# The beginning of a four-layer sequence kernel rewritten, and its output projection moved ahead in the slot

## The chip, the cores and the metric

The kernel runs on one core of a Trainium2 chip. The engines of a core work side by side, each through its own list of instructions in order: TensorE (PE in the profile; its loads of stationary operands stand apart as PEld), VectorE (DVE), ScalarE (ACT), GpSimd (POOL) and SyncE (SP), which here only issues DMA transfers. They wait for each other by semaphores. The metric is the device time of one execution in microseconds; lower is better.

## The reference

`x` is 64 sequences of 64 steps and 256 features; `cond` is 64 x 256. Four residual layers follow each other:

```python
x = x + rnn(x, h0=cond, Wx, Wh, b)          # h = tanh(h @ Wh + x_t @ Wx + b), over the 64 steps
x = x + relay_attention(x, cond, ...)       # 16 heads of 64
x = x + lstm(x, h0=cond, Wx, Wh, b)         # gates i, f, o, g; c = f c + i g; h = o tanh(c)
x = x + rnn(x, h0=cond, ...)

# relay_attention:
q, k = x @ WQ + bq, x @ WK + bk
ak, av = cond @ WK + bk, cond @ WV + bv     # one relay row per sequence
K = [ak, k[t-1], k[t], k[t+1]]              # zero rows before the first and behind the last step
V = [av, k[t-1], k[t], k[t+1]]
out = softmax(q . K / 8) @ V  @ WO + bo
```

All is in float32.

## The kernel before

**Slots.** One Python loop per engine runs over 80 slots. In slot s the first RNN does step s, the keys and queries of the attention lag by 2 and 4 steps (`KEYS`, `SCORES`), the weighing by 6 (`MIX`), the turning of the attention's result by 7 (`TURN`), the output projection by 10 (`OUT`), the LSTM's input gates by 12, the LSTM by 14 and the last RNN by 16. The order on each engine is the order in which the code calls its helpers within a slot; nothing reorders it. Slots 0 to 13 hold only a part of the layers, 16 to 63 all, and the last ones again a part. Weights are loaded and split in the first slots.

**Pairs of steps.** Attention works on pairs of steps: 128 rows are two steps of 64 sequences. Every projection of 1024 columns goes in two halves h of 512, one per slot, so u counts (pair, half). `exact` (L826) makes one float32 product from three passes of operands split into a high and a low part: ScalarE rounds a copy (`split_w`, `split_q`, ...: the `_hi` tiles), VectorE subtracts it from the source (the `_lo` tiles; for queries GpSimd does).

**Keys.** What is projected is x - cond, so that the relay row drops out of the softmax's differences and a step's keys need no bias. `keep_keys` (L439) copies a half from PSUM into a ring, and `move_keys` (L226) has SyncE issue two transfers between the two groups of 64 rows, so that each step sees its neighbours. The zero rows at both ends are here minus the relay's keys (`pad`, L469), written by ScalarE in slots 3 and 65. VectorE multiplies queries by three neighbours (`products`, L652), sums over a head (`sum_products`), and weighs the keys (`weigh`).

**The relay.** `relay_rows` (L818) projects `cond`, present twice over 128 rows, by the key weights in slot 3 and by the value weights in slot 4, two halves each into banks of their own. VectorE adds the bias and makes `relay_k` and `relay_d` (values less keys), 128 x 1024 each. TensorE turns `relay_k` in slot 5, and `project_relay` (L882) multiplies it by the output weights in slot 6: 16 matmuls of 64 columns into the LSTM's bank. ScalarE adds the output bias; GpSimd adds the result to every step (`fold_relay`).

**Output projection.** `project_out(c, h)` (L894) takes four steps at a time: in slots 4c + 10 and 4c + 11, for one half each, 8 tiles by 3 passes of 256 columns. It stands last but the next slot's RNN inputs, behind `turn_att`, `project_gates` and `turn_lstm`. `att_hi` and `att_lo` have two buffers for c. VectorE adds the result in `add_attention` (L694).

**LSTM.** `project_gates` (L846) computes input gates for a pair into `ps_k`, ScalarE seeds that bank with the bias (`seed_gate_x`), copies the result out (`keep_gate_x`), seeds the LSTM's bank (`seed_gates`), and copies the turned hidden state (`keep_h2`), in this order; `lstm_step` of the next slot needs the last two.

## Time and profile before

| | |
|---|---|
| median of 3 runs | 755.42 us (754.97 to 757.84) |
| profiled execution | 756.53 us, of which the span of the trace is 754.7 |
| busy share of the span | TensorE 92%, VectorE 79%, ScalarE 59%, GpSimd 56% |
| DMA queues, share of the 16 engines | 17.2% |

Times in the trace are counted from the span's start. A slot is recognised by ScalarE's tanh at L358: slot s begins with its (s+1)-th row. Rows of the timeline give the start, the length, the engine and line, the tile written and those read, their shapes, and in brackets how long the engine had been idle and what ended that. A matmul on float32 operands is several passes, and the rows count passes.

### The profile page before, as it was taken

What the parts mean: (1) busy time and instruction counts of PE and PEld (TensorE: products, weight loads), DVE (VectorE), ACT (ScalarE), POOL (GpSimd) and SP (SyncE); (2) the same over time, 40 slices, a digit from 0 to 9 for tenths busy, and PEclk for the clock granted to TensorE, in tenths of its full rate; (3) what the DMA queues carried; (4) which work ended last, traced back from release to release, by engine and by line L of the source; (5) the groups of instructions that cost most, each with busy time, mean ns of one, the idle gap of its engine ahead of it and who ended that gap; (6) DMA issues with size and microseconds to landing.
All of it is one profiled execution on the core that took longest, in us unless ns stands there. A gap on an engine that the chain in (4) does not pass through costs nothing.

```text
span 754.7 us, 12927 instructions
## 1 busy us (share of the span) xinstructions
PE 695.3 (92%) x4222; PEld 476.7 (63%) x4222; DVE 594.0 (79%) x965; ACT 446.9 (59%) x1025; POOL 419.1 (56%) x452
## 2 busy tenths in 40 slices
PE   5797889999999999999999999999999999896985
PEld 3565666667665767666676767666676757573642
DVE  1379998888979898879979798888889798888321
ACT  3334456666657575666666575756666675655562
POOL 0008775665656665566646566556656566556101
PEclk9999999999999999999999999999999999999998
DMA  8533111011102121111112121211111011100000
GB/s 314 194 92 119 29 36 29 22 29 43 43 16 57 28 56 29 36 36 43 43 22 56 22 56 30 55 24 35 43 43 44 18 44 24 43 1 14 16 15 15
DMA packets 21474, 36.10 MB, mean 48 GB/s; under 512 B 3488, under 2 KB 11296, under 8 KB 20768
## 3 DMA queue, kind: packets, MB, share of 16 engines
q1 hardware_dynamic: 21408, 35.27, 17.2%
q8 instruction: 35, 0.57, 0.3%
q14 instruction: 31, 0.25, 0.1%
HBM read 14.29 MB, written 4.19 MB: 24 GB/s over the span
## 4 chain that ended last, share of the span: by engine, by line
PE 49%; DVE 20%; ACT 12%; issue 9%; DMA 6%; POOL 2%; SPq 0%; DVEq 0%; ACTq 0%; POOLq 0%
PE ps_lstm L808 10%; DMA key<-key 6%; DVE weighing L668 5%; PE ps_k L829 5%; PE ps_k L831 4%; DVE score L675 4%; PE ps_k L830 4%; PE ps_rnn L779 4%; PE ps_o L829 3%; PE ps_o L830 3%; PE ps_o L831 3%; PE ps_rnn L786 3%; ACT key L446 3%; ACT gates L427 2%; ACT gate_x L407 2%
## 5 line engine op out<-in xcount | busy, mean ns | idle before, releaser
L308 POOL TENSOR_TENSOR att<-relay_weight,relay_d 128x512 f32<-128x512 f32 x64 | 68.2, 1066 | 116.7 <-DVE relay_weight L635 109.6
L808 PE MATMUL ps_lstm<-lstm_wh,h 128*64 128x512 f32 x512 | 123.0, 601 | 10.0 <-ACT h L436 7.9
L668 DVE TENSOR_TENSOR weighing<-ps_q,key 128x1536 f32<-128x1536 f32 (+1 forms) x84 | 113.7, 1373 | 10.4 <-DMA key<-key 6.2
L313 POOL TENSOR_TENSOR weighing<-weighing 128x512 f32<-128x512 f32 x64 | 86.0, 1344 | 56.4 <-DVE weighing L647 56.4
L647 DVE TENSOR_TENSOR weighing<-ps_w,key 128x1536 f32<-128x1536 f32 (+1 forms) x84 | 113.4, 1369 | 1.1
L675 DVE TENSOR_REDUCE score<-weighing 128x24 f32<-128x1536 f32 x64 | 112.2, 1753 | 2.2
L407 ACT ACTIVATE gate_x<-ps_k 64x512 f32<-64x512 f32 x128 | 75.9, 593 | 54.7 <-PE ps_k L831 53.9
L318 POOL TENSOR_TENSOR att<-weighing 128x512 f32<-128x512 f32 x64 | 83.9, 1311 | 9.5 <-POOL weighing L315 0.4
L315 POOL TENSOR_TENSOR weighing<-weighing,att 128x512 f32<-128x512 f32 x64 | 82.3, 1285 | 0.0
L358 ACT ACTIVATE rows<-ps_rnn 128x256 f32<-128x256 f32 (+1 forms) x80 | 27.1, 339 | 87.6 <-PE ps_rnn L786 87.3
L292 POOL TENSOR_TENSOR xd<-X,cond 128x256 f32<-128x256 f32 x32 | 23.6, 738 | 96.1 <-DVE X L613 96.1
L779 PE MATMUL ps_rnn<-rnn_w,X 128*64 128x256 f32 (+1 forms) x640 | 75.6, 359 | 0.4 <-ACT ps_rnn L370 0.4
L829 PE MATMUL ps_o<-att_hi,wo_hi 128*128 128x256 f32 x256 | 74.2, 290 | 0.0
L808 PEld LDWEIGHTS ps_lstm<-lstm_wh,h 128*64 128x64 f32 x512 | 34.0, 137 | 63.4 <-issue 38.1
L596 DVE SCALAR_TENSOR_TENSOR gates<-gates,cell 128x128 f32<-128x128 f32 x64 | 21.5, 336 | 64.0 <-ACT gates L427 63.4
L830 PE MATMUL ps_o<-att_lo,wo_hi 128*128 128x256 f32 x256 | 71.5, 279 | 0.0
L831 PE MATMUL ps_o<-att_hi,wo_lo 128*128 128x256 f32 x256 | 71.4, 279 | 0.0
L786 PE MATMUL ps_rnn<-rnn_w,hid 128*64 128x256 f32 (+1 forms) x640 | 71.0, 344 | 0.0
L829 PE MATMUL ps_k<-wx_hi,x_hi 128*128 128x512 f32 x128 | 55.8, 436 | 6.8 <-ACT ps_k L398 5.7
L797 PEld LDWEIGHTS ps_hid<-identity,rows 128*128 128x128 f32 x128 | 14.2, 141 | 69.6 <-issue 52.0
L332 POOL TENSOR_TENSOR X<-X,hid 128x128 f32<-128x128 f32 x64 | 31.4, 490 | 47.4 <-ACT hid L418 47.4
L829 PE MATMUL ps_q<-wq_hi,q_hi 128*128 128x512 f32 x128 | 51.9, 405 | 5.9 <-ACT ps_q L377 5.8
(110 smaller groups left out, 1670.5 us busy)
## 6 DMA issues: line engine op xcount, KB each, us to landing
key<-key SPq DMA_DIRECT2D x128, 128.0 KB, 2.2
out<-X SPq DMA_DIRECT2D x16, 256.0 KB, 2.5
X<-x_in SPq DMA_DIRECT2D x10, 256.0 KB, 3.0
rnn_w<-rnn_in SPq DMA_DIRECT2D x2, 512.0 KB, 5.7
key<-wk_in SPq DMA_DIRECT2D x1, 1024.0 KB, 7.0
weighing<-wq_in SPq DMA_DIRECT2D x1, 1024.0 KB, 10.7
lstm_wh<-wv_in SPq DMA_DIRECT2D x1, 1024.0 KB, 13.6
X<-x_in SPq DMA_DIRECT2D x1, 1024.0 KB, 15.6
```

Of the source, the lines that this page charges most:

```text
L313: nc.gpsimd.tensor_tensor(mix[:, 0], mix[:, 0], mix[:, 1], ALU.add).then_inc(mix_pair, 1)
L318: nc.gpsimd.tensor_tensor(att[:, u % 2], mix[:, 0], mix[:, 2], ALU.add).then_inc(att_done, 1)
L407: last = nc.scalar.activation(gate_x[g * N:(g + 1) * N, (2 * i + s) % 3], ps_k[s * N:(s + 1) * N], ACT.Copy)
L647: last = nc.vector.tensor_tensor(by_head(mix[:, j:j + n]), w.unsqueeze(2).broadcast_to([P, n * HH, HEAD_DIM]), by_head(key[:, h, a:a + n]) ...
L668: last = nc.vector.tensor_tensor(prod[:, j:j + n], ps_q[:].unsqueeze(1).broadcast_to([P, n, HALF]), key[:, h, a:a + n], ALU.mult)
L675: nc.vector.tensor_reduce(score[:, u % 2, 0:J].rearrange("p j h -> p (j h)"), by_head(prod[:]), AX.X, ALU.add).then_inc(summed, 1)
L779: nc.tensor.matmul(ps_rnn[r, cols], X[:, k, columns(t)], rnn_w[layer][:, 0, k, w], start=False, stop=False, skip_group_check=True)
L786: last = nc.tensor.matmul(ps_rnn[r, cols], hid[:, (slot + 1) % 2, k, layer * N:(layer + 1) * N], rnn_w[layer][:, 1, k, w], start=False, st ...
L808: last = nc.tensor.matmul(ps_lstm[half * N:(half + 1) * N], h2[:, k], lstm_wh[:, k, half], start=False, stop=(k == KT - 1), skip_group_che ...
L829: nc.tensor.matmul(dst, s_hi, m_hi, start=start, stop=False, skip_group_check=True)
L830: nc.tensor.matmul(dst, s_hi, m_lo, start=False, stop=False, skip_group_check=True)
L831: return nc.tensor.matmul(dst, s_lo, m_hi, start=False, stop=stop, skip_group_check=True)
```

## The change

- **Relay rows.** `project_condition` replaces `relay_rows`: `cond` is stationary with 64 columns, and the two halves of 512 go to rows 0 to 63 and 64 to 127 of one bank. Keys in slot 1, values in slot 3. VectorE works on 128 x 512: `relay_nk` (minus the relay's keys) in slot 2, `relay_dd` in slot 3. Biases are loaded as 128 x 512.
- **Pads and spread by DMA.** SyncE copies `relay_nk` into the key ring in slots 2 and 65 (two transfers each), and `relay_dd` to both groups of rows of `relay_d` in slot 4 (four transfers). ScalarE's pads are gone.
- **Relay projection.** `relay_nk` is turned in slot 4; `project_relay` runs in slot 5, with the turned rows stationary and the weights moving, into both groups of rows of `ps_o`; the result is turned back by one matmul in slot 6.
- **Weights.** All splits go by k tiles, and elsewhere: the query weights from slot 1 to slot 2, ScalarE's part of the output weights from slot 4 to slots 3 and 4, ahead of the key copy, VectorE's part of them to GpSimd in slot 4; the LSTM's input weights have a tile of their own, `stage_x`, are loaded with the rest at the start and split in slots 5 and 6 instead of 6. The recurrent weights are loaded in slot 4 instead of 7.
- **Priming matmuls** read `wk_hi` in slot 2 (one pass each) instead of float32 weights in slots 1 and 7.
- **Output projection.** `project_out` is called behind `project_queries`, ahead of `turn_att`; `att_hi` and `att_lo` have one buffer.

```diff
@@ SyncE
+            def pad_ahead():
+                for h in range(2):
+                    sp.dma_start(key[0:N, h, 0], relay_nk[h * N:(h + 1) * N]).then_inc(padded, 16)
+            def spread_relay():
+                for h in range(2):
+                    for r in range(2):
+                        sp.dma_start(relay_d[r * N:(r + 1) * N, h], relay_dd[h * N:(h + 1) * N]).then_inc(spread, 16)
...
+            sp.dma_start(stage_x[:], lstm_x_in.rearrange("p k h g -> p k (h g)")).then_inc(ld_wx, 16)
...
+                if slot == KEYS:
+                    sp.wait_ge(nk_done, 1)
+                    pad_ahead()
                 if slot == 4:
-                    sp.wait_ge(av_mm, 2)
-                    sp.dma_start(stage_x, lstm_x_in.rearrange("p k h g -> p k (h g)")).then_inc(ld_wx, 16)
+                    sp.wait_ge(av_mm, 1)
+                    sp.dma_start(lstm_wh[:], lstm_h_in).then_inc(ld_lstm, 16)
+                    sp.wait_ge(ad_done, 2)
+                    spread_relay()
...
+                if slot == T + 1:
+                    sp.wait_ge(mix_done, T - RING + 2)
+                    pad_behind()
@@ ScalarE
                 if slot == 0:
-                    split_w(wk_hi[:], stage_k, ld_wk, wk_hi_done)
+                    for k in range(KT):
+                        split_w(wk_hi[:, k], stage_k[:, k], ld_wk, wk_hi_done)
+                if slot == 2:
+                    for k in range(KT):
+                        split_w(wq_hi[:, k], stage_q[:, k], ld_wq, wq_hi_done)
+                if slot == 3:
+                    split_w(wo_by_k(wo_hi)[:, 0], stage_o[0], ld_wo, wo_hi_done, KT)
+                if slot == 4:
+                    split_w(wo_by_k(wo_hi)[:, 1], stage_o[1], ld_wo, wo_hi_done, KT)
+                if slot in (5, 6):
+                    split_wx(slot - 5)
...
-                if slot == 3:
-                    act.wait_ge(ak_done, 2)
-                    pad(0, slice(0, N))
...
                 if slot == 4:
-                    for k in range(KT):
-                        split_w(wo_by_k(wo_hi)[:, k], stage_o[k], ld_wo, wo_hi_done, KT)
+                    keep_relay_turned()
@@ GpSimd
+                if slot == 4:
+                    for k in range(KT):
+                        split_wo(k)
@@ VectorE
-                if slot == 6:
-                    split_w(wx_lo[:].rearrange("p k h g -> p k (h g)"), stage_x,
...
+                if slot in (5, 6):
+                    k = slot - 5
+                    split_w(wx_lo[:, k].rearrange("p h g -> p (h g)"), stage_x[:, k],
@@ TensorE
+            def project_condition(dst, w, done):
+
                 for k in range(KT):
+                    for h in range(2):
+                        last = nc.tensor.matmul(dst[h * N:(h + 1) * N], cond2[:, k, 0:N], w[:, k, h * HALF:(h + 1) * HALF],
+                                                start=(k == 0), stop=(k == KT - 1), skip_group_check=True)
                 last.then_inc(done, 1)
...
+                        w = stage_o[h][:, c * D + m * P:c * D + (m + 1) * P]
+                        last = nc.tensor.matmul(ps_o[m * N:(m + 1) * N, 0:P], relay_t[:, c, h], w,
...
+                if slot == 1:
+                    pe.wait_ge(ld_wk, 16)
+                    project_condition(ps_att, stage_k, ak_mm)
...
                 if slot == 3:
-                    for h, ps in enumerate((ps_att, ps_o)):
-                        relay_rows(ps, h, stage_k, ak_mm)
+                    pe.wait_ge(ld_wv, 16)
+                    project_condition(ps_w, stage_v, av_mm)
...
                 if slot == 5:
+                    project_relay()
...
+                c, h = divmod(slot - OUT, CHUNK)
+                if 0 <= c < CHUNKS and h < 2:
+                    project_out(c, h)
                 u = step_of(slot, TURN)
                 if u is not None:
                     turn_att(u)
...
-                c, h = divmod(slot - OUT, CHUNK)
-                if 0 <= c < CHUNKS and h < 2:
-                    project_out(c, h)
```

**TensorE, end of slot 3 and start of slot 4.** Before (a line ends with the number of equal instructions in a row):

```order
L829 MATMUL ps_k<-wk_hi,xd_hi 128x512
L830 MATMUL ps_k<-wk_lo,xd_hi 128x512
L831 MATMUL ps_k<-wk_hi,xd_lo 128x512
L822 MATMUL ps_att<-key,cond 128x512 x2
L822 MATMUL ps_o<-key,cond 128x512 x2
L779 MATMUL ps_rnn<-rnn_w,X 64x128 x4
L786 MATMUL ps_rnn<-rnn_w,hid 64x128 x4
L797 MATMUL ps_hid<-identity,rows 128x128
```

The same place after:

```order
L858 MATMUL ps_k<-wk_hi,xd_hi 128x512
L859 MATMUL ps_k<-wk_lo,xd_hi 128x512
L860 MATMUL ps_k<-wk_hi,xd_lo 128x512
L851 MATMUL ps_w<-lstm_wh,cond 64x512 x4
L808 MATMUL ps_rnn<-rnn_w,X 64x128 x4
L815 MATMUL ps_rnn<-rnn_w,hid 64x128 x4
L826 MATMUL ps_hid<-identity,rows 128x128
```

Slot 3 now holds the value rows, in the form with 64 rows of output; the key rows (`ps_att<-key,cond`, x4) stand in slot 1, where the first priming matmul was.

**ScalarE, slots 3 and 4.** `xd_hi` and `q_hi` are the high parts of the inputs of keys and queries, `hid` the RNN's hidden state. Before:

```order
L418 ACTIVATE hid<-ps_hid 128x2x64
L446 ACTIVATE key<-ps_k 128x512
L456 ACTIVATE xd_hi<-xd 128x256
L451 ACTIVATE q_hi<-X 128x256
L471 ACTIVATE key<-relay_k 64x2x512
L358 ACTIVATE rows<-ps_rnn 128x128
L370 ACTIVATE ps_rnn<-rnn_half_bias 128x128
L377 ACTIVATE ps_q<-q_bias 128x512
L418 ACTIVATE hid<-ps_hid 128x2x64
L446 ACTIVATE key<-ps_k 128x512
L467 ACTIVATE wo_hi<-gate_x 128x1024
L467 ACTIVATE wo_hi<-rnn_w 128x1024
```

After:

```order
L453 ACTIVATE hid<-ps_hid 128x2x64
L502 ACTIVATE wo_hi<-gate_x 128x1024
L481 ACTIVATE key<-ps_k 128x512
L491 ACTIVATE xd_hi<-xd 128x256
L486 ACTIVATE q_hi<-X 128x256
L393 ACTIVATE rows<-ps_rnn 128x128
L405 ACTIVATE ps_rnn<-rnn_half_bias 128x128
L412 ACTIVATE ps_q<-q_bias 128x512
L453 ACTIVATE hid<-ps_hid 128x2x64
L502 ACTIVATE wo_hi<-rnn_w 128x1024
L481 ACTIVATE key<-ps_k 128x512
L506 ACTIVATE att<-ps_att 128x512
```

The pad is gone, and each half of the output weights stands ahead of a key copy.

**TensorE, a slot with output projection.** The row ahead of these is the turning of the attention's result (`ps_att`, four matmuls). Before, from the gate projection on:

```order
L829 MATMUL ps_k<-wx_hi,x_hi 128x512
L830 MATMUL ps_k<-wx_lo,x_hi 128x512
L831 MATMUL ps_k<-wx_hi,x_lo 128x512
L829 MATMUL ps_k<-wx_hi,x_hi 128x512
L830 MATMUL ps_k<-wx_lo,x_hi 128x512
L831 MATMUL ps_k<-wx_hi,x_lo 128x512
L815 MATMUL ps_hid<-identity,gates 128x128
L829 MATMUL ps_o<-att_hi,wo_hi 128x256
L830 MATMUL ps_o<-att_lo,wo_hi 128x256
L831 MATMUL ps_o<-att_hi,wo_lo 128x256
```

After, from the last rows of the output projection on:

```order
L859 MATMUL ps_o<-att_lo,wo_hi 128x256
L860 MATMUL ps_o<-att_hi,wo_lo 128x256
L900 MATMUL ps_att<-identity,att 128x128 x4
L858 MATMUL ps_k<-wx_hi,x_hi 128x512
L859 MATMUL ps_k<-wx_lo,x_hi 128x512
L860 MATMUL ps_k<-wx_hi,x_lo 128x512
L858 MATMUL ps_k<-wx_hi,x_hi 128x512
L859 MATMUL ps_k<-wx_lo,x_hi 128x512
L860 MATMUL ps_k<-wx_hi,x_lo 128x512
L844 MATMUL ps_hid<-identity,gates 128x128
L808 MATMUL ps_rnn<-rnn_w,X 64x256 x4
L815 MATMUL ps_rnn<-rnn_w,hid 64x256 x4
```

The 24 matmuls into `ps_o`, which stood between the LSTM's turning (`ps_hid<-identity,gates`) and the next slot's RNN inputs, now stand ahead of `ps_att`.

## Rows read from the trace of the kernel before

**Rows 1.** windows: us, busy us of five engines, clock, share of DMA, GB/s. Middle.

```profile
416.93:458.90 41.97, 41.30 (x247) 28.28 (x248) 36.40 (x61) 26.67 (x60) 25.97 (x28) 1.00 0.16 38
```

**Rows 2.** timeline, ScalarE: start us, us, instruction. Slots 4 and 5 begin.

```profile
33.26 0.25 ACT L358 ACTIVATE rows<-ps_rnn 128x128 f32<-128x128 f32 x1
...
42.68 0.28 ACT L358 ACTIVATE rows<-ps_rnn 128x128 f32<-128x128 f32 x1 [3.55 <-PE ps_rnn L786]
```

**Rows 3.** timeline, VectorE, slots 4 to 7. In brackets: idle before, and releaser.

```profile
39.76 1.76 DVE L668 TENSOR_TENSOR weighing<-ps_q,key 128x1536 f32<-128x1536 f32 x1 [4.89 <-DMA key<-key]
...
59.49 2.59 DVE L578 TENSOR_TENSOR wx_lo<-lstm_wh,wx_hi 128x2048 fp32r<-128x2048 f32 x1
...
62.00 1.36 DVE L613 TENSOR_TENSOR X<-X,hid 128x128 f32<-128x128 f32 x1
...
65.39 1.74 DVE L668 TENSOR_TENSOR weighing<-ps_q,key 128x1536 f32<-128x1536 f32 x1
```

**Rows 4.** timeline, ScalarE, ends of slots 3 and 4.

```profile
29.71 0.60 ACT L446 ACTIVATE key<-ps_k 128x512 f32<-128x512 f32 x1 [4.61 <-PE ps_o L822]
...
37.14 1.05 ACT L467 ACTIVATE wo_hi<-gate_x 128x1024 fp32r<-128x1024 f32 x1
```

**Rows 5.** timeline, TensorE: a projection, relay rows, an LSTM step (x: passes).

```profile
21.40 0.63 PE L829 MATMUL ps_k<-wk_hi,xd_hi 128*128 128x512 f32 x1
...
26.03 1.88 PE L822 MATMUL ps_att<-key,cond 128*128 128x512 f32 x4
...
114.88 1.94 PE L808 MATMUL ps_lstm<-lstm_wh,h 128*64 128x512 f32 x8 [1.05 <-ACT ps_lstm L384]
```

**Rows 6.** DMA issues before 40 us: KB each, us to landing.

```profile
key<-key SPq DMA_DIRECT2D x6, 128.0 KB, 2.3
...
rnn_w<-wo_in SPq DMA_DIRECT2D x1, 512.0 KB, 17.1
```

**Rows 7.** windows, 20 to 25 us.

```profile
20.00:25.00 5.00, 4.62 (x26) 3.30 (x27) 2.16 (x2) 1.73 (x6) 0.00 (x0) 1.00 1.02 406
```

**Rows 8.** timeline, queue of SyncE.

```profile
9.85 0.51 SPq L256 DMA_DIRECT2D rnn_w<-wo_in  x1
```

**Rows 9.** timeline, TensorE, slots 42 to 46.

```profile
412.45 0.47 PE L829 MATMUL ps_k<-wx_hi,x_hi 128*128 128x512 f32 x1 [0.45 <-ACT ps_k L398]
...
413.93 0.27 PE L815 MATMUL ps_hid<-identity,gates 128*128 128x128 f32 x1
...
418.71 1.89 PE L808 MATMUL ps_lstm<-lstm_wh,h 128*64 128x512 f32 x8
...
425.42 0.27 PE L815 MATMUL ps_hid<-identity,gates 128*128 128x128 f32 x1
...
430.19 1.03 PE L808 MATMUL ps_lstm<-lstm_wh,h 128*64 128x512 f32 x4
...
437.06 0.27 PE L815 MATMUL ps_hid<-identity,gates 128*128 128x128 f32 x1
...
439.30 1.94 PE L808 MATMUL ps_lstm<-lstm_wh,h 128*64 128x512 f32 x8
...
446.06 0.27 PE L815 MATMUL ps_hid<-identity,gates 128*128 128x128 f32 x1
...
448.44 1.94 PE L808 MATMUL ps_lstm<-lstm_wh,h 128*64 128x512 f32 x8 [0.23 <-ACT h L436]
```

**Rows 10.** timeline, slots with one recurrent layer: TensorE, one row of ScalarE.

```profile
121.63 0.27 PE L815 MATMUL ps_hid<-identity,gates 128*128 128x128 f32 x1
...
125.64 1.89 PE L808 MATMUL ps_lstm<-lstm_wh,h 128*64 128x512 f32 x8
...
659.17 1.05 ACT L471 ACTIVATE key<-relay_k 64x1024 f32<-64x1024 f32 x1
...
707.92 0.33 PE L815 MATMUL ps_hid<-identity,gates 128*128 128x128 f32 x1 [0.71 <-DVE gates L607]
```

**Rows 11.** timeline, GpSimd, slot 6.

```profile
60.08 3.14 POOL L318 TENSOR_TENSOR att<-weighing 128x512 f32<-128x512 f32 x1
```

More of the change, by code:

```diff
@@ L718, in _ @@
                     add_rnn0(u)
-                if slot == 0:
-                    split_w(wk_lo[:], stage_k, wk_hi[:], wk_hi_done, wk_lo_done)
+                if slot < KT:
+                    split_w(wk_lo[:, slot], stage_k[:, slot], wk_hi[:, slot], wk_hi_done, wk_lo_done, slot)
+                if slot == 2:
+                    set_relay_keys()
+                    for k in range(KT):
+                        split_w(wq_lo[:, k], stage_q[:, k], wq_hi[:, k], wq_hi_done, wq_lo_done, k)
+                if slot == 3:
+                    set_relay_values()
                 if t is not None:
@@ L816, in turn_lstm @@
                                  is_transpose=True, skip_group_check=True).then_inc(turned, 1)
[L818 to L820 removed]
+            def project_condition(dst, w, done):
                 for k in range(KT):
[L822 to L823 removed]
+                    for h in range(2):
+                        last = nc.tensor.matmul(dst[h * N:(h + 1) * N], cond2[:, k, 0:N], w[:, k, h * HALF:(h + 1) * HALF],
+                                                start=(k == 0), stop=(k == KT - 1), skip_group_check=True)
                 last.then_inc(done, 1)
```

184 lines of the change are left out of this document (83 added, 101 removed).

## The prediction

> **What bounds the kernel now.** I read the engines' shares on the page first, then the windows of one period in the middle, then the times at which ScalarE begins each slot (its tanh), then the timeline of the first 70 us. From slot 16 to 63 the work repeats every four slots: 41.97 us, of which TensorE is busy 41.30 at the full granted clock, VectorE 36.40 [rows 1]. So the middle (twelve periods) is TensorE's, and only its small waits can be won or lost there. The beginning is another regime. Slot 4 alone, with far less work in it than a slot of the middle, takes 9.4 us [rows 2], and VectorE's first product of queries and keys starts at 39.76 after an idle wait of 4.89 [rows 3]. From the fourth product (65.39) to about 115 us VectorE hardly pauses, and slots 8 to 13 follow it. I therefore measure the beginning by how much earlier that fourth product starts, and take it that this shift reaches slot 14 whole.
>
> **The beginning, step by step.** Before, ScalarE's copy of the second keys waits 4.61 us for the relay rows [rows 4], because TensorE computes them in slot 3 twice over (all 128 rows alike). One of two such pieces takes 1.88 for two matmuls of 512 columns [rows 5]; two of them hold some 3.5 us, and slot 4 has two more for the values. The new form is four matmuls with 64 stationary columns that go to the two groups of PSUM rows. The trace has that form in the LSTM step: eight passes in 1.94 [rows 5]. So each relay projection costs 1.9 and not 3.5. The first moves to slot 1, where passes run as at the lower clock level, 1.2 GHz (512 columns take 0.63 at 21.40 [rows 5], some 0.4 later, though the granted clock is recorded as 1.00): up to 3.7 us, which replace a priming matmul of about 1.8 and the time that TensorE waited there for the query weights' split. Slot 2 then begins where it did, at about 19.5 (bounds 19.0 and 20.2).
>
> Forward from there, with durations of the same operations. Slot 2: the split of the query weights has moved behind the tanh; slot 3 begins at 23.4. Slot 3: ScalarE's first half of the split of the output weights comes before the key copy and waits for both halves of these weights. They landed at 9.85 + 17.1 = 27.0 [rows 6, 8]; 0.5 MB of bias is gone ahead of them (0.25 each of k and v), 1.2 us at the 406 GB/s of that stretch [rows 7], so 25.8. Split 1.05 [rows 4], key copy 0.60, two conversions 0.8: slot 4 begins at 28.5, not 33.26. The pad and the duplicated VectorE additions are off this path. Slot 4: tanh and seed 0.6, query seed 0.6, hidden copy 0.3, to 30.0; second half of the split to 31.05, key copy to 31.65; its move by DMA takes 2.3 [rows 6]. The first product starts at 33.9 in place of 39.76: **5.9 us** earlier. Slot 5 begins at about 33.6, not 42.68.
>
> In slots 5 and 6 ScalarE has half of the LSTM's input weights (doubling 0.4, split 1.05) ahead of each key copy, and each product waits for the move behind that copy. Second: first product done 35.7, query seed 36.3, hidden copy 36.6, weights 38.05, keys 38.7, moved 41.0. Its sum ends at 44.5, the maxima at 45.1, the exponentials and the hidden copy at 45.9, weights 47.3, keys 47.9, moved 50.2: third product. Before, a whole split of 2.59 and an addition of 1.36 stood between the third product's sum and the next weighing [rows 3]; now only 1.2 + 0.3: sum to 53.7, split 54.9, addition 55.1, weighing 56.9, one conversion. The fourth product starts at 57.3: **8.1 us** earlier than 65.39. The subtraction halves for the output weights go to GpSimd, 4 to 5 us at twice VectorE's time, while GpSimd waits for slot 5 anyway: nothing, while slot 5's first GpSimd work comes at 37.7 or later. The relay projection itself, in slot 5, is 16 matmuls of 128 columns in pairs, some 1.8 in place of 3.8; TensorE waits for query seeds there. The four transfers that spread the relay values and the 1 MB of recurrent weights stand ahead of the key moves of slot 5 on SyncE's queue: five issues of about half a microsecond from 32.3, over by 35; the next key copy ends at 38.7. The bounds of the whole term are -5 (the output weights land at 28, or moves take twice as long once) and -10 (slot 1 at the full clock, no wait for the weights).
>
> One neighbour of this term: a subtraction on GpSimd beside one on VectorE. The addition that normally takes 0.29 took 1.36 [rows 3] while GpSimd's ran 3.14 in place of 1.3 [rows 11]. The Trainium skill (GPSIMD Engine Reference, Specifications) says that the SBUF interfaces are shared, and that VectorE instructions with two SBUF inputs contend; by that rule the trace agrees, and GpSimd's new pair speaks against this part of the change. In the sum it would be at most 1.1 us on the short addition of slot 4, which has 3 us to the first product, so I leave the sum alone and let the upper end hold it.
>
> **The output projection.** It moves from behind the LSTM's transposition to behind the queries: 24 matmuls, 2.80 us, in two slots of four. In slot 42 TensorE waits before the gate projection (0.45 in the row [rows 9], 0.65 from issue to issue), since ScalarE's seed is late; the projection would cover that. But it covered something else where it was. After a gate projection ScalarE copies it out, seeds the next gates and copies the turned h2; the next LSTM step starts 2.24 us (437.06 to 439.30) or 2.38 us (446.06 to 448.44) after the transposition [rows 9]. In project-out slots the same distance is 4.78 (413.93 to 418.71) and 4.77 (425.42 to 430.19) [rows 9], because 2.80 us of projection lie between. Moved ahead, the LSTM step waits for ScalarE in all four slots. Slot 42: transposition at 413.93 + 2.80 - 0.70 = 416.03, LSTM at 418.27, 0.44 earlier than 418.71. Slot 43: 425.42 - 0.44 + 2.80 + 2.38 = 430.16, against 430.19. So a period gains 0.03: **nothing**. Bounds: -0.33 a period (half of the covered wait stays a gain) and +0.33 (the seed is late for another reason): 4 us either way over twelve.
>
> Where one recurrent layer runs, the recurrent matmuls between are shorter and more shows. From 121.63 to 125.64 is 4.01 us [rows 10]; it becomes 2.80 + 2.24, a loss of 1.0 in slot 15; slot 16 adds 2.80 + 2.38 - 4.78 = 0.4: **+1.4** on entering (0.5 to 2). At the end, slots 66, 67, 70 and 71 owe 1.1 to 1.3 each. Against it: the last pad's copy (1.05 [rows 10]) leaves ScalarE, VectorE's chain covers slot 67, and TensorE's waits before the transposition, as the 0.71 of slot 71 [rows 10], are now filled. I take **+0.4** (-1 to +3). One buffer in place of two for the split attention costs nothing: the half that is written in a slot was read by the projection one slot earlier. The new pad transfers are issued in slot 65 about 9 us before their products.
>
> **The sum.** -8.1 + 1.4 + 0 + 0.4 = -6.3. On the profiled execution's span of 754.7 that is 748.4, on its own 756.53 it is 750.2; on the median of 755.42, which I predict, 749.1. What a measurement of this kernel can tell from no change is about 0.5%, 3.8 us.
>
> **Rivals.**
> The projection frees its wait in full, 0.65 a period, because ScalarE's chain to h2 shortens as well when nothing else queues there: 12 x 0.65 = 7.8 more, 741.3. For it: the row of 0.45. Against: the distance of 2.24 to 2.38 is the same in slots with and without a seed wait. Chance 0.12.
> The beginning gives little over a third, since transfers and not engines bind it: key moves that queue behind the spread, the 1 MB and the earlier input weights come 2 us later two times, -4 for -8.1: 753.2. For it: the first product waited for a move [rows 3], and the first 30 us are all transfer. Against: these loads end by about 31 us. Chance 0.16.
> Slower than before: the LSTM's wait for ScalarE is paid and the seed wait isn't won back (VectorE, which makes the seed late, is simply later by as much). Then slot 43 loses 0.26 and slot 44 0.40, 0.66 a period, 7.9 in all: 757.0. It passes the old time once a period loses 0.53. For it: VectorE has no idle time before the late seed. Against: TensorE doesn't need VectorE for its 2.80 us of projection, so the seed has that time. Chance 0.09, a third of it beyond 0.5% where the beginning is short too.
> The forecast itself: 0.63, within 745 to 752.5.
>
> **How the numbers follow.** The range reaches into the second rival and to the better half of the unknown steady term: 743.5 to 754, which leaves out most of the first and third rival. Faster by over 0.5% (below 751.6): the first rival, nine tenths of the forecast and a part of the second, 0.73. Within 0.5%: 0.22. Slower: 0.05.
>
> **What would show it.** After the change: tanh of slots 4 and 5 near 28.5 and 33.6; the first and fourth product near 33.9 and 57.3; a relay projection of eight passes near 1.9 us; a period of four slots at 41.9 within 0.3, with TensorE waiting for h2 before the LSTM step in every slot and no wait for the seed in project-out slots; the distance from transposition to LSTM step 2.2 to 2.4 everywhere. I am wrong if the period moves by more than 0.3 us, or if VectorE's fourth product is not 6 to 10 us earlier, or if that shift is gone at slot 14.

## The result and the profile after

| | before | after |
|---|---|---|
| median | 757.32 us (754.97 to 759.61, 20 runs) | 753.38 us (751.02 to 755.43, 20 runs) |
| profiled execution, span | 754.7 us | 751.2 us |
| TensorE, VectorE, share of the span | 92%, 79% | 91%, 78% |

The ratio is 0.9948, 95% interval 0.9938 to 0.9958: 3.9 us less, where 749.1 on 755.42 meant 6.3 less. It lies in the range, near its upper end, and on the edge of "within 0.5%".

A kernel of this shape is best compared by the start of ScalarE's tanh in each slot. The table gives that start less the start in the kernel before, in us, from one trace each.

| slot | 5 | 9 | 14 | 20 | 62 | 72 | span |
|---|---|---|---|---|---|---|---|
| forecast | -9.1 | -8.1 | -8.1 | -6.7 | -6.7 | -6.3 | -6.3 |
| after | -7.6 | -6.2 | -7.3 | -5.7 | -5.4 | -3.2 | -3.5 |

(Between slots 5 and 72 the forecast row is the prediction's sum so far.) So in this trace the beginning gave 2 us less than forecast, the middle kept what it got, and the end lost 2.2 and not 0.4. Part of the last figure is a lower clock and no work of the change, as the slots' lengths below show.

ScalarE's timeline of the changed kernel, the tanh of slots 4 and 5 (33.26 and 42.68 in [rows 2]; forecast 28.5 and 33.6):

```profile
28.53 0.28 ACT L393 ACTIVATE rows<-ps_rnn 128x128 f32<-128x128 f32 x1 [1.46 <-PE ps_rnn L815]
...
35.09 0.28 ACT L393 ACTIVATE rows<-ps_rnn 128x128 f32<-128x128 f32 x1 [0.44 <-PE ps_rnn L815]
```

VectorE's timeline of the changed kernel: the split of slot 3's key inputs, then the first, second and fourth product (39.76 and 65.39 for the first and fourth in [rows 3]):

```profile
28.34 2.12 DVE L650 TENSOR_TENSOR xd_lo<-xd,xd_hi 128x256 fp32r<-128x256 f32 x1
...
35.40 1.76 DVE L700 TENSOR_TENSOR weighing<-ps_q,key 128x1536 f32<-128x1536 f32 x1 [4.74 <-DMA key<-key]
...
43.49 1.76 DVE L700 TENSOR_TENSOR weighing<-ps_q,key 128x1536 f32<-128x1536 f32 x1 [2.62 <-DMA key<-key]
...
59.23 1.75 DVE L700 TENSOR_TENSOR weighing<-ps_q,key 128x1536 f32<-128x1536 f32 x1
```

The first product starts 4.4 us earlier (5.9 forecast), the fourth 6.2 (8.1). The first and the second wait for a key move, the fourth no longer. And a split of 0.43 us takes 2.12, beside this row of GpSimd:

```profile
27.83 2.35 POOL L349 TENSOR_TENSOR wo_lo<-gate_x,wo_hi 128x1024 fp32r<-128x1024 f32 x1
```

TensorE's relay projections of eight passes; 1.9 was forecast for the second, up to 3.7 for the first:

```profile
14.85 3.68 PE L851 MATMUL ps_att<-key,cond 128*64 128x512 f32 x8
...
25.67 1.94 PE L851 MATMUL ps_w<-lstm_wh,cond 128*64 128x512 f32 x8
```

The middle, one period of four slots in the windows' view (columns as in [rows 1], 41.97 there):

```profile
410.72:452.66 41.94, 41.30 (x245) 27.92 (x244) 35.59 (x61) 26.71 (x60) 26.06 (x29) 1.00 0.16 39
```

and TensorE's turning of h and its next LSTM step, in the end of a slot with the output projection and of one without; the four rows answer to [rows 9], where the distance was 4.8 in the first kind of slot and 2.3 in the other:

```profile
422.33 0.27 PE L844 MATMUL ps_hid<-identity,gates 128*128 128x128 f32 x1
...
424.72 1.94 PE L837 MATMUL ps_lstm<-lstm_wh,h 128*64 128x512 f32 x8 [0.23 <-ACT h L471]
...
431.48 0.27 PE L844 MATMUL ps_hid<-identity,gates 128*128 128x128 f32 x1
...
433.71 1.94 PE L837 MATMUL ps_lstm<-lstm_wh,h 128*64 128x512 f32 x8
```

The distance is now 2.39 and 2.23 in both kinds. Over 140 to 620 us the groups of instructions say the same. The last figures of a row are the idle time ahead of the group and what ended it. Before:

```profile
L808 PE MATMUL ps_lstm<-lstm_wh,h 128*64 128x512 f32 x368 | 88.0, 599 | 3.9 <-ACT h L436 2.8
L829 PE MATMUL ps_k<-wx_hi,x_hi 128*128 128x512 f32 x92 | 40.1, 436 | 3.9 <-ACT ps_k L398 3.9
```

After:

```profile
L837 PE MATMUL ps_lstm<-lstm_wh,h 128*64 128x512 f32 x368 | 89.1, 605 | 7.4 <-ACT h L471 5.4
L858 PE MATMUL ps_k<-wx_hi,x_hi 128*128 128x512 f32 x92 | 40.3, 438 | 0.0
```

The wait for the gate projection's seed (3.9) is gone, the one ahead of the LSTM step grew by 3.5, and the period stayed. One wait was exchanged for another.

### The profile page after: what moved, and what is told of

It reads as the page before. It is cut to its first block, busy times and chain, and to the rows that moved or that the text cites. A ratio compares the mean times of both kernels' runs of the same rounds, so it can differ in the third digit from the quotient of the medians.

```text
span 751.2 us, 12936 instructions
## 1 busy us (share of the span) xinstructions
PE 686.5 (91%) x4217; PEld 465.1 (62%) x4217; DVE 582.9 (78%) x964; ACT 445.7 (59%) x1026; POOL 424.1 (56%) x454
## 3 DMA queue, kind: packets, MB, share of 16 engines
q1 hardware_dynamic: 22048, 35.80, 17.6%
## 4 chain that ended last, share of the span: by engine, by line
PE 68%; ACT 12%; issue 9%; DVE 7%; DMA 2%; POOL 1%; SPq 0%; ACTq 0%; DVEq 0%; POOLq 0%
PE ps_lstm L837 16%; PE ps_k L860 7%; PE ps_k L858 7%; PE ps_k L859 7%; ACT gate_x L442 6%; PE ps_o L858 4%; PE ps_o L860 4%; PE ps_o L859 4%; PE ps_att L900 3%; PE ps_q L858 3%; PE ps_q L859 3%; PE ps_q L860 3%; PE ps_hid L826 3%; ACT h L471 2%; ACT ps_lstm L419 2%
## 5 line engine op out<-in xcount | busy, mean ns | idle before, releaser
L498 ACT ACTIVATE att_hi<-ps_att 128x512 fp32r<-128x512 f32 x64 | 38.2, 598 | 101.1 <-PE ps_att L900 101.1
L345 POOL TENSOR_TENSOR att<-weighing 128x512 f32<-128x512 f32 x64 | 82.0, 1282 | 9.2
L837 PEld LDWEIGHTS ps_lstm<-lstm_wh,h 128*64 128x64 f32 x512 | 31.2, 136 | 81.8 <-ACT h L471 44.1
L858 PE MATMUL ps_o<-att_hi,wo_hi 128*128 128x256 f32 x256 | 71.8, 281 | 0.8 <-DVE att_lo L723 0.8
L628 DVE SCALAR_TENSOR_TENSOR gates<-gates,cell 128x128 f32<-128x128 f32 x64 | 19.5, 305 | 63.0 <-ACT gates L462 63.0
L858 PE MATMUL ps_k<-wk_hi,xd_hi 128*128 128x512 f32 x128 | 55.6, 435 | 1.3 <-DVE xd_lo L650 1.3
```

The lines of the kernel that those rows point to most:

```text
L345: nc.gpsimd.tensor_tensor(att[:, u % 2], mix[:, 0], mix[:, 2], ALU.add).then_inc(att_done, 1)
L837: last = nc.tensor.matmul(ps_lstm[half * N:(half + 1) * N], h2[:, k], lstm_wh[:, k, half], start=False, stop=(k == KT - 1), skip_group_che ...
L858: nc.tensor.matmul(dst, s_hi, m_hi, start=start, stop=False, skip_group_check=True)
```

## The experiments

Theory after the result: the new place of the output projection costs at the entry and at the end, where one recurrent layer runs, and the split of 2.12 us costs the beginning 1.5. Rivals: the end's loss belongs to other parts of the change; the beginning is bound by transfers. On the first question the place of the output projection is shown to cost; how much of that is the entry's and how much the end's stays in part open. In the second the theory and its rival each hold in part. Medians are compared with those of the kernel before from the same runs (756.72, 757.66 and 757.41 us).

| slot (less before, as above) | 5 | 9 | 14 | 20 | 62 | 72 | span |
|---|---|---|---|---|---|---|---|
| after | -7.6 | -6.2 | -7.3 | -5.7 | -5.4 | -3.2 | -3.5 |
| again | -7.3 | -6.3 | -7.6 | -6.0 | -5.6 | -2.9 | -3.2 |
| out_behind | -9.5 | -8.1 | -7.8 | -7.9 | -7.6 | -8.5 | -6.2 |
| before_out_ahead | +0.1 | -0.5 | -1.8 | -0.1 | +0.8 | +3.1 | +1.5 |
| out_behind_alone | -7.5 | -6.1 | -5.8 | -5.8 | -5.5 | -4.7 | -6.3 |
| end_behind | -6.3 | -5.7 | -6.9 | -5.3 | -5.0 | -4.1 | -2.7 |
| wo_late | -9.7 | -7.3 | -8.5 | -6.8 | -6.6 | -5.3 | -3.1 |
| wo_waits | -8.6 | -6.7 | -6.4 | -4.7 | -4.3 | -1.7 | -2.1 |
| loads_later | -8.7 | -5.7 | -7.0 | -5.4 | -5.2 | -2.5 | -2.8 |
| h2_first | -9.6 | -8.4 | -8.1 | -8.9 | -17.6 | -18.6 | -19.3 |
| h2_first_out_behind | -7.9 | -6.6 | -6.3 | -6.4 | -6.4 | -6.8 | -10.2 |
| h2_first_tuned | -9.8 | -7.4 | -8.6 | -9.4 | -18.0 | -19.1 | -19.7 |
| h2_first_loads_later | -7.4 | -4.5 | -4.1 | -4.9 | -13.5 | -14.8 | -15.3 |

### The place of the output projection: out_behind, before_out_ahead

out_behind takes the changed kernel and calls `project_out` behind `turn_lstm` again; before_out_ahead does the reverse to the kernel before, and nothing else:

```diff
@@ TensorE, before_out_ahead
+                c, h = divmod(slot - OUT, CHUNK)
+                if 0 <= c < CHUNKS and h < 2:
+                    project_out(c, h)
                 u = step_of(slot, TURN)
...
                     turn_lstm(t)
-                c, h = divmod(slot - OUT, CHUNK)
-                if 0 <= c < CHUNKS and h < 2:
-                    project_out(c, h)
```

> The changed kernel with its new beginning, and the output projection put back behind the transposition of the new h, as before. Own theory (the beginning gives 7.3 us at slot 14, and the new place of the output projection costs 1.4 on entering the middle, 0.3 over the middle and 2.2 at the end): 7 to 8 us less than before, a ratio of about 0.990, with the tanh of slot 14 some 7.3 us earlier than before and that of slot 72 still 7 us earlier. Rival A (the end loses its 2 us by the beginning's part of the change, as the pads by DMA or the single buffer of the split attention): slots 66 to 71 are as long as in the changed kernel, and the total gain is 5 to 6 us. Rival B (the new place costs nothing, the early lead is lost along the way by itself): 4 us, ratio 0.995.

> The kernel before with the output projection put behind the queries, and nothing else. Own theory: 3 to 4.5 us slower than before (1.4 in slots 15 and 16, some 0.3 over the middle, 2.2 from slot 63 to 72), ratio 1.004 to 1.006. Rival A (the end's loss belongs to the new beginning's code): 1.5 to 2 us slower. Rival B (the place costs nothing): within 1 us.

Measured: out_behind 750.39 us (ratio 0.9919, 0.9902 to 0.9937), 6.3 less than before, between the 7 to 8 of its theory and the 5 to 6 of rival A; before_out_ahead 760.11 (1.005, 1.0032 to 1.0067), 3.4 more, as its theory said. The two halves, -6.3 and +3.4, make -2.9 where the whole made -3.9: they add up within the intervals. The new place is a loss in both surroundings, 3.4 us on the old kernel and 2.4 on the new one (-3.9 against -6.3).

To say where, single slots have to be compared, since the granted clock of TensorE fell to its lower level for a part of some slots in some traces. Lengths of slots in us, from one tanh to the next; a star marks a slot whose mean granted clock was below 0.9 (0.82 to 0.84):

| slot | 9 | 10 | 12 | 14 | 15 | 63 | 66 | 67 | 68 | 69 | 70 | 71 |
|---|---|---|---|---|---|---|---|---|---|---|---|---|
| before | 9.5* | 8.8 | 9.1 | 10.7 | 11.4 | 10.6 | 9.0 | 9.1 | 7.9 | 8.9 | 8.6 | 8.2 |
| before_out_ahead | 7.5 | 10.1 | 8.7 | 11.2 | 12.2 | 12.2 | 10.3 | 10.5 | 6.3 | 9.6* | 8.9 | 8.6 |
| out_behind | 7.5 | 9.7 | 10.6* | 10.5 | 11.4 | 10.6 | 9.0 | 9.2 | 8.2 | 8.9 | 8.6 | 8.2 |
| out_behind_alone | 7.5 | 9.7 | 10.6* | 10.5 | 11.4 | 12.2 | 9.0 | 9.2 | 8.1 | 9.9* | 8.5 | 8.2 |
| end_behind | 7.5 | 10.1 | 8.7 | 11.2 | 12.2 | 12.2 | 9.1 | 9.2 | 8.2 | 10.4* | 8.2 | 8.2 |
| after | 7.5 | 10.1 | 8.7 | 11.3 | 12.2 | 12.2 | 10.3 | 10.5 | 6.3 | 10.5* | 8.9 | 8.6 |
| wo_late | 7.5 | 10.1 | 8.7 | 11.3 | 12.2 | 12.2 | 10.3 | 10.5 | 6.3 | 8.9 | 8.9 | 8.6 |
| wo_waits | 7.5 | 10.1 | 10.3* | 11.3 | 12.2 | 12.2 | 10.3 | 10.5 | 6.3 | 10.3* | 8.9 | 8.6 |

At the end after and again lose 3.1 to 3.5 more than out_behind between slots 62 and 72, and before_out_ahead 2.3 more than before. But 1.4 to 1.6 of the former and 0.7 of the latter is slot 69 at the lower clock. Compared without such a slot, wo_late (which has the changed kernel's code there) with out_behind, the new place costs 2.1: slots 63, 66 and 67 pay 1.3 to 1.5 each, slots 70 and 71 0.3 to 0.4, and slot 68 gives 1.9 back, slots 62 and 64 0.7 together. On the old kernel it is 1.7. The rest of the change gives 0.8 there: slot 65, where the old pad stood, is 1.1 shorter, the others 0.2 longer in sum. The fall in slot 69 doesn't go with the place: end_behind and out_behind_alone have the old place there and show it. Slot 69 of after, then of wo_late, with the same 38 passes on TensorE, which had just waited 2.46 us for GpSimd in both (columns as in [rows 1]):

```profile
680.93:691.43 10.50, 6.96 (x38) 4.25 (x36) 6.82 (x10) 4.70 (x12) 9.14 (x9) 0.84 0.00 0
```

```profile
680.38:689.30 8.92, 5.38 (x38) 3.05 (x36) 6.83 (x10) 4.71 (x12) 7.71 (x8) 1.00 0.00 0
```

The waits of TensorE at the end agree, with 2.1 us more of them for h2; columns: total us, times, longest. The changed kernel, 653 to 692 us:

```profile
PE ps_lstm L837 <- ACT h L471: 4.9, 5, 1.1
```

out_behind in the same slots, 651 to 688 us:

```profile
PE ps_lstm L837 <- ACT h L471: 2.8, 3, 1.1
```

At the entry the forecast had 1.4, and slots 14 and 15 together are 1.3 to 1.5 us longer in every trace of the table with the new place than in those with the old one. It hardly shows in the sums because the clock fell elsewhere: in slot 9 of before, which its successors didn't repeat (2.0 shorter, of which slot 10 takes back 0.9), and in slot 12 of out_behind. With a fall in slot 12 on both sides, wo_waits loses 1.7 more from slot 9 to 20 than out_behind. In slot 12 the clock fell in all three traces of the changed kernel with the old place at the entry (out_behind, out_behind_alone, h2_first_out_behind) and in three of nine with the new one (wo_waits, h2_first, h2_first_loads_later). Whether the old place brings that fall about, and so costs some 1.6 us itself, was not tried.

In the middle, from slot 20 to 62, before_out_ahead loses 0.9 (over half of it in slot 60), out_behind 0.2 and after 0.3.

### Entry or end: out_behind_alone, end_behind

```diff
@@ TensorE, out_behind_alone (end_behind: slot < T, and slot >= T below)
-                if 0 <= c < CHUNKS and h < 2:
+                out_now = 0 <= c < CHUNKS and h < 2
+                if out_now and alone(slot) is None:
                     project_out(c, h)
...
                     turn_lstm(t)
+                if out_now and alone(slot) is not None:
+                    project_out(c, h)
```

> The changed kernel with the output projection behind the queries only where both recurrent layers run (slots 16 to 63), and at its old place where one runs. Own theory (the loss is one of the single-layer slots alone): the entry and the end are as in the kernel before, 7 to 7.5 us less than before, ratio 0.990 to 0.991, within 0.5 us of the variant that has it behind everywhere. Rival (the place costs or gains in the middle as well, by up to 0.1 us a period): 1 us or more apart from that variant.

> The changed kernel with the output projection at its old place from slot 64 on only. Own theory (in slots 10 to 16 the new place first lends 1.5 us and then takes them back, so the entry costs nothing and all of the loss is in the end): 750.5, as with the old place in all single-layer slots, ratio to before 0.992. Rival (the entry's 1.4 us are a loss of their own): 1 to 1.5 us above that variant, 751.5 to 752.

out_behind_alone: 750.55 (0.9921, 0.9902 to 0.9939), as expected. Its trace passes slot 20 like after (-5.8 against -5.7), but with the lower clock in slot 12 (10.6 us, 8.7 in after); slots 14 and 15 are 1.5 us shorter. end_behind: 753.59 (0.9942, 0.9923 to 0.9961), no faster than after and slower than both its theory and its rival expected. In its trace the shift from slot 62 to 72 is 0.9, against 2.2 and 2.7 in after and again, so the end is better by 1.3 to 1.8; then slots 76 and 77 are 2.0 us longer than in after, at a lower clock (below). Its times reach from 748.76 to 756.4, and its interval overlaps with that of out_behind_alone.

The two kernels differ at the entry alone, slots 10 to 15, and their ratios by 0.0021, some 1.6 us, which the intervals leave open. So the medians lean towards a loss at the entry, and by them the old place at the end alone wins nothing; the traces show a loss at both ends, 1.7 and 2.1 us at like clock, and stretches at the lower clock that hide it or add to it. That the new place costs is shown. How its cost is divided in a typical run is not: one trace for a kernel can't say how often the clock falls where.

### The beginning: wo_late, wo_waits, loads_later, again

```diff
@@ GpSimd, wo_late
-                if slot == 4:
+                if slot == 5:
                     for k in range(KT):
                         split_wo(k)
@@ GpSimd, wo_waits, in split_wo
                 pool.wait_ge(wo_hi_done, k + 1)
+                pool.wait_ge(xd_lo_done, 2)
@@ SyncE, loads_later
-            sp.dma_start(stage_x[:], lstm_x_in.rearrange("p k h g -> p k (h g)")).then_inc(ld_wx, 16)
...
                 if slot == 4:
-                    sp.wait_ge(av_mm, 1)
-                    sp.dma_start(lstm_wh[:], lstm_h_in).then_inc(ld_lstm, 16)
+                    sp.dma_start(stage_x[:], lstm_x_in.rearrange("p k h g -> p k (h g)")).then_inc(ld_wx, 16)
                     sp.wait_ge(ad_done, 2)
                     spread_relay()
+                if slot == 6:
+                    sp.wait_ge(av_mm, 1)
+                    sp.dma_start(lstm_wh[:], lstm_h_in).then_inc(ld_lstm, 16)
```

> The changed kernel with GpSimd's two subtractions for the output weights one slot later (slot 5), away from VectorE's split of slot 3's key inputs. Own theory (the 0.43 us subtraction took 2.12 beside GpSimd's, and this delays the first product by 1.5 us): that subtraction takes 0.5, the first product starts at 33.9 to 34.2 in place of 35.40, the fourth 1 to 1.5 us earlier, and the whole is 1 to 1.5 us faster than the changed kernel. Rival (the collision moves into slot 5 and costs the same there, on a copy or a sum of VectorE): the first product is earlier, the fourth is not, and the time is that of the changed kernel within 0.5 us.

> The changed kernel with two 1 MB transfers issued later on SyncE's queue: the LSTM's input weights in slot 4 behind the key moves and not in the opening run, its recurrent weights in slot 6 and not ahead of the spread in slot 4. Theory A (the first product waits for transfers that stand behind the opening loads; where GpSimd's subtractions were moved away it started at 35.33 all the same): pads and key moves land 1 to 2 us earlier, the first product at 33.5 to 34.3, the second at 41 to 42 (43.49 in the changed kernel), 1.5 to 2.5 us less in all, about 751.3. Theory B (the 2.12 us subtraction on VectorE beside GpSimd's is what delays it): the first product stays within 0.5 of 35.4, the second is up to 1 us earlier, 0 to 1 us less in all.

> The changed kernel, with GpSimd's subtractions for the output weights held until VectorE has split slot 3's key inputs. Own theory: that split takes 0.4 to 0.9 in place of 2.12, slot 5 begins near 33.2 in place of 35.09, the first product near 34.3 in place of 35.40, and slots 8 to 20 are 1 to 2 us earlier: 751.5 to 752.5, ratio to before some 0.993. Rival (the transfers decide, the wait only moves): the first product stays at 35 or later and the whole is within 0.5 us of the changed kernel.

> The changed kernel once more, for a second trace of its beginning. Own theory (in which order GpSimd's subtraction for the output weights and VectorE's split of the key inputs begin is decided by tenths of a microsecond in the landing of the output weights): if GpSimd's begins first, the split takes over 2 us and slot 5 begins about 5 us after xd's split, some 35.1; if VectorE's begins first, it takes under 1 us and slot 5 begins near 33.2. Rival (the second half of the beginning belongs to something that differs between the kernels): slot 5 begins at 35.1 whatever the order of the two.

wo_late 753.87 us (0.9962, 0.9946 to 0.9977), loads_later 754.5 (0.9965, 0.9946 to 0.9984), wo_waits 753.08 (0.9949, 0.993 to 0.9968), again 753.32 (one run): none differs from the changed kernel. None reached the gain that its own theory, or theory A, named; for wo_waits the rival was right. What each did inside is more telling. VectorE in wo_late and then in wo_waits:

```profile
27.46 0.95 DVE L650 TENSOR_TENSOR xd_lo<-xd,xd_hi 128x256 fp32r<-128x256 f32 x1
...
35.33 1.76 DVE L700 TENSOR_TENSOR weighing<-ps_q,key 128x1536 f32<-128x1536 f32 x1 [6.05 <-DMA key<-key]
```

```profile
28.81 0.67 DVE L651 TENSOR_TENSOR xd_lo<-xd,xd_hi 128x256 fp32r<-128x256 f32 x1
...
35.90 1.76 DVE L701 TENSOR_TENSOR weighing<-ps_q,key 128x1536 f32<-128x1536 f32 x1 [3.71 <-DMA key<-key]
```

The long split is gone, slot 5 begins 1 to 2 us earlier (33.03 and 34.11), and the first product starts no earlier. It waits for a move: in wo_late SyncE issues its two halves at 30.78 and 31.29, and the product starts at 35.33, 4.0 to 4.5 us on, where a move takes 2.2 us at the median of all. The moves and pads of slots 2 and 3, issued from 22.58 on, were still landing behind the opening loads, the last at 34.5. That is the rival. VectorE and ScalarE in loads_later:

```profile
34.23 1.76 DVE L701 TENSOR_TENSOR weighing<-ps_q,key 128x1536 f32<-128x1536 f32 x1 [2.46 <-DMA key<-key]
```

```profile
39.35 0.42 ACT L524 ACTIVATE stage_x<-stage_x 128x256 f32<-128x256 f32 x1 [2.53 <-DMA stage_x<-lstm_x_in]
```

With 1 MB less in the opening run the earlier moves have landed by 32.0. The move issued at 31.74 lands after 2.2 us and the product starts at 34.23; in wo_waits, where VectorE's split also ran first, a move issued at 31.86 takes 3.7 and the product starts at 35.90. (After's 35.40 is no fair partner, because there the split was late too.) With neither limit, from the start of slot 4 (28.69) to the product takes 5.5 us, where the forecast had 5.4. h2_first_loads_later is the other case: the moves landed by 31.3, but the split took 2.49 beside GpSimd's subtraction, and the product starts at 35.59. But the input weights, now loaded behind, arrive late: ScalarE waits 2.53 for them ahead of the second key copy, and the second product comes at 43.87 (43.49 in the changed kernel). The transfer was moved off one product and onto the next.

The Trainium skill (DMA: Bandwidth & Descriptors, Queues, rings and completion order) says that a transfer's semaphore write lands only after every earlier write of the same DMA engine; by that rule a small move behind megabytes signals late, and the moves of 4 us in place of 2.2 agree.

Seven traces share the code of slots 0 to 9: after, again, out_behind, out_behind_alone, end_behind, h2_first and h2_first_out_behind. Their shift at slot 9 lies between -5.7 and -6.6 five times, where GpSimd's subtraction began first, and at -8.1 and -8.4 in the two where VectorE's split did. out_behind is one of these (GpSimd, then VectorE):

```profile
28.28 2.59 POOL L349 TENSOR_TENSOR wo_lo<-gate_x,wo_hi 128x1024 fp32r<-128x1024 f32 x1
```

```profile
27.89 0.71 DVE L650 TENSOR_TENSOR xd_lo<-xd,xd_hi 128x256 fp32r<-128x256 f32 x1
...
34.50 1.76 DVE L700 TENSOR_TENSOR weighing<-ps_q,key 128x1536 f32<-128x1536 f32 x1 [3.48 <-DMA key<-key]
```

Which begins first goes with when the output weights land: in after ScalarE splits them at 24.54 without waiting, in out_behind it waits until 25.37 for them, and everything of GpSimd's follows. ScalarE's wait is 0 to 0.24 us in the five, 1.2 and 1.5 in the two. An earlier transfer made a later slot. So the forecast's beginning of -8.1 does occur. Holding GpSimd back by a wait gives -6.7 in wo_waits: the product then waits for the move, and of the 1.4 us that it lacks, 0.9 are there at the start of slot 4 already, since its slots 0 and 1 were longer. Collision and transfers are two limits close to each other, and taking away one shows the other. These are single traces, and the opening alone differs by up to a microsecond between traces of the same code; the medians show no gain from any of the three edits.

### What bounds the middle: h2_first, h2_first_out_behind, h2_first_tuned

ScalarE's order at a slot's end was: gate projection's two copies, next gates' seed, turned h2. In even slots the seed uses gates that were kept a slot ago, in odd slots only the first of the two copies:

```diff
@@ ScalarE, h2_first
-                if v is not None:
-                    keep_gate_x(v)
+                kept = v
+                if kept is not None and kept % 2 == 1:
+                    keep_gate_x(kept, 0)
                 v = step_of(slot, LSTM - 1)
                 if v is not None:
                     seed_gates(v)
                 if t is not None:
                     keep_h2(t)
+                if kept is not None:
+                    if kept % 2 == 0:
+                        keep_gate_x(kept, 0)
+                    keep_gate_x(kept, 1)
@@ seed_gates
-                act.wait_ge(gate_x_kept, 2 * (t // 2) + 2)
+                act.wait_ge(gate_x_kept if t % 2 else gate_x_half, 2 * (t // 2) + 2)
```

> The changed kernel, and on ScalarE the turned h2 and the seed of the next gates ahead of the copy of the gate projection where they don't need it (even steps), ahead of its second half where they need only the first (odd steps). Own theory (with the output projection ahead, TensorE's only waits in the middle, 0.64 us a period, are for h2, 0.55 of them): the period goes from 41.9 to 41.3 or 41.4, slots 16 to 62 gain 6 us, the end's single-layer slots up to 0.6 each, some 5 us: 743 to 746 us, 8 to 10 less than the changed kernel. Rival (another wait stands 0.1 us behind, as VectorE's new h or the seed of the gate projection): the period stays within 0.15 of 41.9, 751 to 753 us.

> The same order on ScalarE, with the output projection behind the transposition of the new h, as before the change. Own theory (there the h2 wait is covered by the output projection in two slots of four, and what TensorE waits for is the seed of the gate projection, 0.65 in slot 42, which this order does not bring earlier): the middle gains little, the period stays at 41.6 to 41.9; 1 to 2 us less than out_behind's 750.4 by the slots at the end, so slower than h2_first by 3 us or more. Rival (the place of the output projection doesn't matter once h2 is early): within 1.5 us of h2_first.

> h2_first, with GpSimd's subtractions held as in wo_waits and the LSTM's recurrent weights loaded in slot 6 rather than ahead of the spread. Own theory: 1 to 3 us less than h2_first's 736.9 (first product near 34.2 always, the second key move 2.5 and not 3.6), 734 to 736. Rival (the first slots are bound by the opening transfers, of which this moves none): within 0.7 us of h2_first.

> Both edits together on the changed kernel. If the two are independent, their gains add: own theory 8 to 12 us less than the changed kernel, 741 to 745 us. Rival (the earlier start is lost again before slot 16): that of h2_first alone within 0.5 us.

h2_first: 736.89 us (0.9725, 0.9696 to 0.9754), 16.5 less than the changed kernel's median. h2_first_out_behind: 746.46 (0.9858, 0.9828 to 0.9887). h2_first_tuned, with wo_waits' wait and the recurrent weights loaded in slot 6: 736.55 (0.9726, 0.9704 to 0.9749), no different from h2_first. loads_later's edit on top of h2_first gave 736.96 (0.9743, 0.9709 to 0.9776). So neither edit of the beginning adds to it, against the own theory of both runs. h2_first itself won nearly twice what its theory expected.

By the traces h2_first is 15.8 us ahead of after at the end of the span. 2.3 of them are there at slot 9, before the edit can act (VectorE's split began first), 0.9 come up to slot 20, 9.0 from slot 20 to 62, 3.3 from 62 to 72 and 0.3 behind.

The groups of 140 to 620 us again, h2_first and then h2_first_out_behind:

```profile
L841 PE MATMUL ps_lstm<-lstm_wh,h 128*64 128x512 f32 x368 | 86.8, 592 | 0.0
L862 PE MATMUL ps_k<-wx_hi,x_hi 128*128 128x512 f32 x94 | 40.9, 435 | 2.0 <-ACT ps_k L434 1.9
```

```profile
L841 PE MATMUL ps_lstm<-lstm_wh,h 128*64 128x512 f32 x366 | 86.3, 592 | 0.0
L862 PE MATMUL ps_k<-wx_hi,x_hi 128*128 128x512 f32 x92 | 40.0, 434 | 10.6 <-ACT ps_k L434 10.5
```

With h2 early the LSTM step waits for nothing. Where the projection stands ahead, the seed of the gate projection is nearly covered too and the period falls; where it stands behind, TensorE waits 10.5 us for that seed and the middle gains nothing (-6.4 at slot 20 and at slot 62). h2_first's period:

```profile
402.29:443.35 41.06, 40.88 (x246) 28.34 (x245) 35.29 (x61) 26.65 (x60) 25.93 (x29) 1.00 0.16 39
```

So 0.88 a period, more than the 0.55 expected from the idle brackets. These count from the modelled end of the last pass: from start to start it is 1.12 or 1.27 us from the recurrent step to the LSTM step in the changed kernel and 0.86 in h2_first, and where it is 1.12 no bracket stands (as at 433.71 above), though 0.26 are waited.

## Why the prediction was right and wrong

- **Relay rows, pads, their place** (1.9 and up to 3.7; slot 3 at 23.4): right, 1.94, 3.68 and 23.67.
- **First product at 33.9, "5.9 us earlier"**: wrong, 35.40. Two steps failed. "Key copy to 31.65": it ended at 32.8, since TensorE waited for the split of 2.12. And "its move by DMA takes 2.3": true for this late one, but a move issued at 30.8 to 31.5, as forecast, took 3 to 4.5 (out_behind, wo_late). Each delays the product alone: from the start of slot 4 it comes after 6.1 to 7.7 us with the transfers alone (h2_first, out_behind, wo_waits, wo_late), after 7.2 with the long split alone (h2_first_loads_later) and after 5.5 with neither (loads_later), where the forecast had 5.4. The prediction let the loads end "by about 31", but the moves and pads issued behind them landed until 33.6 in the changed kernel.
- **The collision**: wrong in its place. The prediction priced it at most 1.1 on slot 4's short addition and took "the sum alone"; it fell on the split of slot 3's key inputs, 1.7 us, on the path to slot 5.
- **Second and third product, 41.0 and 50.2**: 43.49 and 52.34. The second move took 3.6 us from issue (39.89), behind the recurrent weights and the spread, where the prediction had all that "over by 35".
- **-8.1 in sum**: -6.2 at slot 9. That is half of the second rival, "transfers and not engines bind" (chance 0.16): it said two delays of 2; they were 1.5 at the first product and 1.0 more at the second, and the first was the split's as much as the transfers'. That its 753.2 is close to the 753.38 measured is luck: the kernel before measured 757.32 and not 755.42, the rival meant 2.2 less than before, and 3.9 were measured.
- **Entry, +1.4**: right in its mechanism and size, 1.3 in slots 14 and 15, though after's sum from slot 9 to 20 is +0.5. The difference is mostly luck: the clock had fallen in slot 9 of the trace of before, which is worth some 1.1 by slot 11.
- **Middle, nothing**: right, +0.3 from slot 20 to 62, by the mechanism given: seed wait gone, h2 wait in its place, distances 2.23 and 2.39. Both rivals on the middle fell. But "nothing" hid a price: the new place was worth 10 us once h2 came early (h2_first against h2_first_out_behind), which the prediction, with the order on ScalarE fixed, didn't ask.
- **End, "+0.4 (-1 to +3)"**: the mechanism right, the term mis-sized, and another one missing. 2.2 to 2.7 were measured, of which 1.4 to 1.6 are slot 69 at the lower clock, for which the sum had no term. The 0.7 to 1.3 that are left are the place's 2.1 less the 0.8 that the pad's slot gives (and, in after, slot 64, 0.6 shorter than in the others). The debts were set at 1.1 to 1.3 in slots 66, 67, 70 and 71, 4.8 in all, with slot 67 covered; slot 67 pays its 1.3 in full, slots 70 and 71 only 0.3 to 0.4, slot 63 pays 1.5, which the prediction didn't see, and slot 68 gives 1.9 back.

From after's row of the table: 1.9 missed in the beginning, 0.9 too much at the entry (slots 9 to 20), 0.3 in the middle, 1.8 at the end, and 0.3 won behind slot 72: 1.9 - 0.9 + 0.3 + 1.8 - 0.3 = 2.8, the difference of -3.5 and -6.3. Most of the 0.9 and of the 1.8 is the clock's, in slot 9 of the one trace and in slot 69 of the other. So the step that failed for certain is the beginning's: its products wait for the split and for the moves.

## What to carry to other kernels

When an engine's work is moved to cover a wait, look at what it covered where it stood; if that is another engine's chain, the period stays until the chain is shortened, and then it pays more than the first move (here 9 us in the middle and some 3 at the end for an order of three helpers on ScalarE). An output that another engine waits for goes ahead of copies that nobody waits for yet. A small transfer behind an opening burst must be priced from a row inside the burst, not from its median. And before a difference between two traces is given to the change, see slot by slot whether the clock fell in one of them.

## What the runs showed of the hardware

- **Two operands from SBUF on VectorE beside GpSimd.** The 128x256 split takes 0.43 us alone, 2.12 to 2.49 in the traces where GpSimd's 128x1024 subtraction had begun, 0.42 to 0.86 where it began first; then slot 4's 0.28 us addition takes 1.60 to 2.10. In after GpSimd's ends at 30.18 and the split at 30.46. The Trainium skill (SBUF — State Buffer, SBUF: two separate sides) says that the shared port pair is a lock held for the whole instruction, by whichever starts first; the trace agrees, and this is the better model than the prediction's share.
- **The clock inside the run.** In six traces the granted clock fell in slot 12, wo_waits, out_behind and h2_first among them. In wo_waits TensorE had waited 1.86 us for a seed just before, in after 1.87, and there it stayed full. Windows of 2 us, wo_waits and then after:

```profile
96.00:98.00 2.00, 2.00 (x8) 1.70 (x7) 1.97 (x3) 0.64 (x2) 1.10 (x2) 0.50 0.34 74
```

```profile
96.00:98.00 2.00, 2.00 (x13) 1.64 (x12) 1.90 (x5) 1.18 (x3) 1.05 (x1) 1.00 0.33 72
```

  Slot 12 then takes 10.28 us in place of 8.71. wo_waits won 0.6 by slot 9 and lost 1.6 here; in h2_first slots 14 to 16, which waited for h2 in after, gave it back. In slot 69 it is the same: TensorE waited 2.46 us in before, after, again, out_behind, out_behind_alone, before_out_ahead and wo_late alike, and the clock fell behind that wait in four of them, at a cost of 0.7 to 1.6 us. A short wait may cost nothing or as much again, and one trace doesn't say which.
- **The clock at the end.** With only short work left, the clock falls in some of the last slots, in other ones in each kernel (740 to 744 us at 0.57 before; 744 to 748 at 0.50 after). Slots 76 to 78 take 13.1 us in before_out_ahead and out_behind_alone, 14.2 in after and 16.7 in out_behind and wo_late, so a shift at slot 72 doesn't have to reach the span. What decides it was not tried.
